# A spectral filter over 16 images: x held and moved in 16 rows of one channel block, two tiles projected between the batches, expansions in pairs from step 8

## The chip, the core and the metric

The kernel runs on one core of a Trainium2 chip. The metric is the device time of one execution in microseconds (us). Five engines work side by side and meet at semaphores: TensorE (PE, with its weight loads as PEld), VectorE (DVE), ScalarE (ACT), GpSimd (POOL, idle here) and SyncE (SP), which issues every transfer of this kernel into one queue that 16 DMA engines serve. TensorE runs at 2.4 GHz where the granted clock reads 1.00 and at 1.2 GHz where it reads 0.5.

## What is computed

x has the shape (16, 256, 128, 128) in float32: 16 images of 256 channels, 268 MB that must be read once and written once. The heart of the reference:

```python
x_proj = jnp.einsum('mc,bchw->bmhw', w_in, x)            # 256 channels to 16
fs = fftshift(fft2(x_proj, norm='ortho'))
mag_avg = jnp.abs(fs).mean(axis=1)
energy = segment_sum(mag_avg * high_mask, bin_idx, 180)  # per image, 180 angles
# smoothed, two peaks found; gain 1.2 near a peak, 0.8 elsewhere above the radius
x_enh = ifft2(ifftshift(fs * gain)).real
out = jnp.einsum('cm,bmhw->bchw', w_out, x_enh)          # 16 back to 256
return x + out
```

No output row of an image can be written before all its rows have been read, because the gain hangs on the whole spectrum. The kernel therefore keeps each image in on-chip memory from its load to its store.

## The kernel before

The 16 images are 16 batches. A **tile** is 8 image rows of all 256 channels; with two channel blocks k of 128 channels (one per partition) a tile is two **halves** of 128 partitions x 4 KB, 512 KiB each. `x_slots` has 23 slots, each a tile with both halves: 16 for the batch in work and 7 (`SPARE`) for the next. The slots are a ring: tile t of a batch takes the slot of the tile that came 23 earlier, so t = 7 to 15 take those of tiles 0 to 8 of the batch before, and wait (`slot_free`) until its store has landed.

Work goes round in a period per batch, with three stages on the compute engines:

- **The pause.** When all 16 tiles are projected, `transform` makes the spectrum (PE L534, L543), `sum_modes` and `sum_bins` the energies, and VectorE's `direct` finds the peaks and scales the spectrum (L789 to L831, a chain of small steps). Beside it PE projects the first `AHEAD` = 3 tiles of the next batch (`project` L421, ScalarE's copy L612, `turn_tile` L439). Then `back` (L583) turns the spectrum back and `filter_rows` (L463) makes the first output rows.
- **The stream**, steps s = 0 to 12. Each step expands the old batch: `expand(e)` (L482, 8 calls of a matmul that run as 16) makes two halves in PSUM and VectorE adds both into x in place (`add`, L720, semaphore `added`). `ORDER` counts them: expansion 2i gives (tile 2i, k 0) and (tile 2i+1, k 0), expansion 2i+1 the same two tiles at k 1. From step 3 on a step also turns a tile and projects the tile s of the new batch. From tile 8 on VectorE folds each turned tile (`fold`, L713 and L714). `EXPANDS` says which expansions a step has: one in steps 0 to 8, two in steps 9, 10 and 11, the last in step 12. `WARM_BEFORE` puts 16 warming matmuls (L445) into step 8.
- **The tail.** Steps 13 to 15 project and turn what is left; step 16 turns tile 15, its fold ends, and L534 of the next pause begins. All of the last tiles' turns share PSUM bank 7, so a turn waits for the fold before it.

SyncE's queue for one period is written out by hand in program order: during the stream 4 half stores, then loads of halves of tiles 7 to 15 with 1.5 stores between two loads, up to 19 stores (`NEEDED`), with the last loads behind them; then the other 13 stores with the loads of the 7 spare tiles among them. A wait in this queue holds back everything behind it: a store waits for its add, a load for its slot.

Of the kernel before, what the change touches and what calls it, by code (L numbers as in the profile page):

```python
# [18 lines left out]
P = 128  # L19
# [41 lines left out]
LATE_HALVES = [(t, k) for t in range(SPARE, TILES) for k in range(NK)]  # L61
SPARE_HALVES = [(t, k) for t in range(SPARE) for k in range(NK)]
STORES_BETWEEN = 3
# [116 lines left out]
def spectral_filter(nc, x, w_in_t, w_out_t, mats, theta, bin_counts, reach, out):  # L180
# [4 lines left out]
    x_tiles = x.rearrange("b (k p) (t r) w -> b t p k (r w)", k=NK, r=ROWS)  # L185
    out_tiles = out.rearrange("b (k p) (t r) w -> b t p k (r w)", k=NK, r=ROWS)

    with ExitStack() as ctx:
# [6 lines left out]
        xs = sb("x_slots", [P, SLOTS, NK, ROWS * W])  # L195
# [78 lines left out]
        x_loaded = [[sem(f"x_loaded{s}_{k}") for k in range(NK)] for s in range(SLOTS)]  # L274
        slot_free = [[sem(f"slot_free{s}_{k}") for k in range(NK)] for s in range(SLOTS)]
# [29 lines left out]
        class Batch:  # L305
# [8 lines left out]
            def slot(self, t):  # L314
                return (TILES * self.number + t) % SLOTS

            def loads(self, t):
                return (TILES * self.number + t) // SLOTS + 1

            def freed(self, t):  # L320
                uses = (TILES * self.number + t) // SLOTS
                return 16 * uses
# [14 lines left out]
        def _(sp):  # L337
# [5 lines left out]
            def load(b, t, k):  # L343
                slot = b.slot(t)
                if b.freed(t) > 0:
                    sp.wait_ge(slot_free[slot][k], b.freed(t))
                sp.dma_start(xs[:, slot, k], x_tiles[b.number, t][:, k]).then_inc(x_loaded[slot][k], 16)

            def store(b, n):
                t, k = ORDER[n]  # L350
                slot = b.slot(t)
                sp.wait_ge(added, b.at(PAIRS, n + 1))
                sp.dma_start(out_tiles[b.number, t][:, k], xs[:, slot, k]).then_inc(slot_free[slot][k], 16)

            def step(b):

                if b.number == 0:
                    for t in range(TILES):  # L360
                        for k in range(NK):
                            load(b, t, k)
                        if t == BANDS:
# [503 lines left out]
```

## Time and profile before

| what | value |
|---|---|
| median of 3 runs (lowest to highest) | 1385.91 us (1383.92 to 1389.36) |
| the profiled execution | 1385.72 us, span 1383.9 us |
| mean granted clock of TensorE | 0.984 |
| busy: PE, PEld, DVE, ACT | 85%, 56%, 67%, 23% of the span |
| DMA, queue of SP | 97.9% of 16 engines' span |
| moved | 540.94 MB, 391 GB/s in the mean |
| x loads, out stores | 512 each, of 512 KB; 10.1 and 9.6 us from issue to landing |

The span holds a start (the first batch is loaded and projected, with nothing old to store), 15 equal periods, and an end (the last batch is expanded and stored). The busy shares are means over stages with different limits, so a change is read from the period: where the DMA rate sits at its highest, where it drops, and which wait ends last before each stage.

### The profile page before, as it was taken

What the parts mean: (1) busy time and instruction counts of PE and PEld (TensorE: products, weight loads), DVE (VectorE), ACT (ScalarE), POOL (GpSimd) and SP (SyncE); (2) the same over time, 40 slices, a digit from 0 to 9 for tenths busy, and PEclk for the clock granted to TensorE, in tenths of its full rate; (3) what the DMA queues carried; (4) which work ended last, traced back from release to release, by engine and by line L of the source; (5) the groups of instructions that cost most, each with busy time, mean ns of one, the idle gap of its engine ahead of it and who ended that gap; (6) DMA issues with size and microseconds to landing.
All of it is one profiled execution on the core that took longest, in us unless ns stands there. A gap on an engine that the chain in (4) does not pass through costs nothing.

```text
span 1383.9 us, 32120 instructions
## 1 busy us (share of the span) xinstructions
PE 1180.1 (85%) x13876; PEld 777.1 (56%) x13876; DVE 923.2 (67%) x1525; ACT 316.4 (23%) x833; POOL 0.2 (0%) x4
## 2 busy tenths in 40 slices
PE   7888888988898888888888898888888888889865
PEld 3564655655565564655656565554654646556553
DVE  0476685667758576685667757577585776766677
ACT  2221312222131221322222132221322213232210
POOL 0000000000000000000000000000000000000000
PEclk9999999999999999999999999999999999999998
DMA  9969999999999999999999999999999999999949
GB/s 360 395 231 415 399 410 412 392 415 394 416 409 401 411 394 413 397 410 408 390 406 393 416 399 389 398 381 414 408 390 395 391 414 406 403 412 396 414 176 363
DMA packets 148699, 540.94 MB, mean 391 GB/s; under 512 B 16848, under 2 KB 17232, under 8 KB 148432
## 3 DMA queue, kind: packets, MB, share of 16 engines
q1 hardware_dynamic: 148560, 538.89, 97.9%
q8 instruction: 111, 1.82, 0.5%
q14 instruction: 28, 0.23, 0.0%
HBM read 270.39 MB, written 268.44 MB: 389 GB/s over the span
## 4 chain that ended last, share of the span: by engine, by line
PE 47%; DMA 25%; DVE 20%; ACT 4%; issue 3%; SPq 1%; DVEq 0%
PE ps L482 14%; DMA x_slots<-in_x 12%; DMA out<-x_slots 12%; DVE x_slots L720 9%; PE ps L421 7%; PE ps L463 5%; PE ps L583 5%; PE ps L534 4%; PE ps L445 3%; PE ps L439 3%; PE ps L543 2%; ACT image L651 2%; DVE spectrum L836 2%; PE ps L554 1%; PE ps L566 1%
## 5 line engine op out<-in xcount | busy, mean ns | idle before, releaser
L720 DVE TENSOR_TENSOR x_slots<-ps,x_slots 128x1024 f32<-128x1024 f32 x512 | 604.0, 1219 | 159.5 <-PE ps L482 159.5
L482 PE MATMUL ps<-room,w_out_sb 32*128 32x256 f32 x4096 | 296.8, 402 | 105.9 <-DVE x_slots L720 104.8
L421 PE MATMUL ps<-x_slots,w_in_sb 128*32 128x256 f32 x4096 | 288.9, 390 | 30.3 <-DMA x_slots<-in_x 28.8
L482 PEld LDWEIGHTS ps<-room,w_out_sb 32*128 32x128 f32 x4096 | 195.2, 185 | 193.5 <-issue 187.8
L612 ACT COPY projected<-ps 128x256 f32<-128x256 f32 x256 | 95.4, 372 | 423.3 <-PE ps L421 423.3
L421 PEld LDWEIGHTS ps<-x_slots,w_in_sb 128*32 128x32 f32 x4096 | 101.9, 109 | 141.1 <-DMA x_slots<-in_x 51.2
L445 PE MATMUL ps<-mats_sb 128*128 128x256 bf16 x1028 | 156.1, 279 | 4.3 <-DMA mats_sb<-in_mats 4.3
L463 PE MATMUL ps<-mats_sb,spectrum 128*128 128x128 f32 x1024 | 146.0, 286 | 4.6 <-DVE spectrum L836 4.6
L463 PEld LDWEIGHTS ps<-mats_sb,spectrum 128*128 128x128 f32 x1024 | 126.4, 194 | 32.3 <-issue 23.2
L713 DVE TENSOR_TENSOR image<-image,ps 128x128 f32<-128x128 f32 x128 | 50.5, 395 | 131.5 <-PE ps L439 131.4
L439 PE MATMUL ps<-mats_sb,projected 128*128 128x128 f32 x512 | 112.9, 303 | 20.1 <-ACT projected L612 17.6
L445 PEld LDWEIGHTS ps<-mats_sb 128*128 128x128 bf16 x1028 | 91.9, 100 | 60.9 <-issue 44.6
L625 ACT COPY room<-ps 128x256 f32<-128x256 f32 x128 | 47.7, 372 | 316.0 <-PE ps L463 316.0
L439 PEld LDWEIGHTS ps<-mats_sb,projected 128*128 128x128 f32 x512 | 51.8, 141 | 101.9 <-ACT projected L612 57.1
L743 DVE TENSOR_TENSOR image<-image 128x260 f32<-128x260 f32 x64 | 27.3, 427 | 97.1 <-ACT image L651 95.1
L618 ACT COPY image<-ps 128x128 f32<-128x128 f32 x128 | 49.7, 388 | 116.9 <-PE ps L439 116.9
L583 PE MATMUL ps<-mats_sb,spectrum 128*128 128x128 f32 x512 | 62.9, 282 | 13.0 <-DVE spectrum L831 13.0
L583 PEld LDWEIGHTS ps<-mats_sb,spectrum 128*128 128x128 f32 x512 | 59.9, 196 | 17.5 <-DVE spectrum L831 10.8
L534 PE MATMUL ps<-mats_sb,image 128*64 128x130 f32 x1024 | 61.0, 278 | 5.3 <-DVE image L714 5.3
L534 PEld LDWEIGHTS ps<-mats_sb,image 128*64 128x64 f32 x1024 | 57.1, 138 | 9.9 <-DVE image L714 9.9
L543 PE MATMUL ps<-image,mats_sb 128*128 128x260 f32 x256 | 61.1, 389 | 0.0
L543 PEld LDWEIGHTS ps<-image,mats_sb 128*128 128x128 f32 x256 | 46.8, 188 | 10.5 <-ACT image L646 2.8
(54 smaller groups left out, 547.2 us busy)
## 6 DMA issues: line engine op xcount, KB each, us to landing
x_slots<-in_x SPq DMA_DIRECT2D x512, 512.0 KB, 10.1
out<-x_slots SPq DMA_DIRECT2D x512, 512.0 KB, 9.6
bin_counts_sb<-in_bin_counts SPq DMA_DIRECT2D x1, 1150.5 KB, 16.8
mats_sb<-in_mats SPq DMA_DIRECT2D x1, 482.0 KB, 3.6
w_out_sb<-in_w_out_t SPq DMA_DIRECT2D x8, 16.0 KB, 10.1
theta_sb<-in_theta SPq DMA_DIRECT2D x1, 65.0 KB, 9.0
reach_sb<-in_reach SPq DMA_DIRECT2D x1, 65.0 KB, 11.0
w_in_sb<-in_w_in_t SPq DMA_DIRECT2D x1, 16.0 KB, 3.3
```

What stands on the lines that cost most here:

```text
L421: mm = nc.tensor.matmul(pj[BAND * j:BAND * j + BAND, :], w_in_sb[:, k, :], xs[:, b.slot(t), k, 2 * W * rows:2 * W * rows + 2 * W], start=( ...
L439: mm = nc.tensor.transpose(tr[:, to, :], pc[:, W * r:W * r + W], matrix["ident"])
L445: nc.tensor.matmul(ps[:, bank, 0:C], idle[:, 0:P], idle, start=True, stop=True, skip_group_check=True)
L463: mm = nc.tensor.matmul(yp[:, i, :], turned_rows[:, sine, half_block, rows, :], table, start=(sine == 0), stop=(sine == 1), skip_group_che ...
L482: mm = nc.tensor.matmul(expanded[n % 3][:, bank, columns], w_out_sb[rows, e, P * k:P * k + P], y_sb[block % 4][rows, :], start=True, stop= ...
L534: mm = nc.tensor.matmul(half[g][64 * d:64 * d + 64, m // 2, place], xt[:, MG * g + m, 64 * d:64 * d + 64], table, start=True, stop=True, t ...
L543: mm = nc.tensor.matmul(spec[g][:, c], matrix["fold"], half_done[:, MG * g:MG * g + MG, c, :], start=True, stop=True, skip_group_check=True)
L583: mm = nc.tensor.matmul(back_h[g][:, m, :], spectrum[:, MG * g + m, 1:1 + P], matrix["back_h"], start=True, stop=True, skip_group_check=True)
L612: nc.scalar.copy(pc[:], pj).then_inc(pc_copied, 1)
L618: nc.scalar.copy(rows, src).then_inc(xt_written, 1)
L713: nc.vector.tensor_tensor(lower, upper, late, ALU.subtract)
L720: nc.vector.tensor_tensor(rows, expanded[n % 3], rows, ALU.add).then_inc(added, 1)
```

## The change

1. **Slots and transfers.** A slot now holds a **unit**: 16 rows (two tiles) of one channel block, 128 partitions x 8 KB, 1 MiB. Unit 2i + k stands for tiles 2i and 2i+1 of block k. There are still 23 slots of the same size. Loads and stores move a whole unit in rows of 8 KB, with two exceptions: units 0 and 1 are stored in two halves each (`store_parts`), and the last two tiles are loaded as four halves (`load_late`, tile 14 first). One semaphore pair per slot takes the place of one per half.
2. **SyncE's order.** Two units of stores (4 half stores) first, then 1.5 unit stores per unit load, 9 unit stores (`NEEDED`) ahead of the four late half loads, then the other 7 with the spare units' loads among them.
3. **`AHEAD` is 2.** Tile 2 is projected in step 2 of the stream; 8 warming matmuls stand ahead of the two projections that stay in the pause.
4. **`EXPANDS`**: one expansion in steps 0 to 7, two in steps 8 to 11, none in step 12.

`project` now needs both units of its pair of tiles, except for tiles 14 and 15. The core of the diff:

```diff
-AHEAD = 3
+AHEAD = 2
-EXPANDS = [(s,) for s in range(9)] + [(9, 10), (11, 12), (13, 14), (15,), (), (), (), ()]
+EXPANDS = [(s,) for s in range(8)] + [(8, 9), (10, 11), (12, 13), (14, 15), (), (), (), (), ()]
-FIRST_STORES = 4
-STORES_PER_TILE = 3
-NEEDED = max(ADDED[t, k] for t in range(TILES - SPARE) for k in range(NK))
-STORES_BETWEEN = 3
+UNITS = TILES
+FIRST_STORES = 2
+NEEDED = UNITS - SPARE
+STORES_BETWEEN = 2
+def unit_of(t, k):
+    return NK * (t // 2) + k
+def store_parts(unit):
+    return 2 if unit < 2 else 1
...
-        xs = sb("x_slots", [P, SLOTS, NK, ROWS * W])
+        xs = sb("x_slots", [P, SLOTS, 2 * ROWS * W])
...
+            def load(b, unit):
+                slot = b.slot(unit)
+                if b.freed(unit) > 0:
+                    sp.wait_ge(slot_free[slot], b.freed(unit))
+                sp.dma_start(xs[:, slot], x_units[b.number, unit // NK, unit % NK]).then_inc(x_loaded[slot], 16)
...
-                    due = min(FIRST_STORES + STORES_PER_TILE * i // NK, NEEDED)
+                for unit in range(SPARE, UNITS - NK):
+                    due = min(FIRST_STORES + 3 * (unit - SPARE) // 2, NEEDED)
                     for n in range(issued, due):
                         store(b.before(), n)
                     issued = due
-                    load(b, t, k)
+                    load(b, unit)
+                assert issued == NEEDED
+                load_late(b)
...
-                    pe.wait_ge(x_loaded[b.slot(t)][k], b.loads(t) * 16)
+                    if t < TILES - 2:
+                        pe.wait_ge(x_loaded[b.slot(unit)], b.loads(unit) * 16)
+                    else:
+                        pe.wait_ge(late_loaded[t % 2][k], b.at(16, 16))
...
                 if b.number > 0:
+                    keep_warm(8)
                     for t in range(AHEAD):
```

SyncE's queue around the last loads of a batch, in the second stream; `added` is the count of adds, `slot_freeS_k` (before) and `slot_freeS` (after) say that the slot's old content has been stored. Before:

```order
L353 DMA out_0<-x_slots 128x1024 [waits added]
L347 DMA x_slots<-in_x 128x1024 [waits slot_free20_1]
L353 DMA out_0<-x_slots 128x1024 [waits added] x2
L347 DMA x_slots<-in_x 128x1024 [waits slot_free21_0]
L347 DMA x_slots<-in_x 128x1024 [waits slot_free21_1]
L347 DMA x_slots<-in_x 128x1024 [waits slot_free22_0]
L347 DMA x_slots<-in_x 128x1024 [waits slot_free22_1]
L347 DMA x_slots<-in_x 128x1024 [waits slot_free0_0]
L347 DMA x_slots<-in_x 128x1024 [waits slot_free0_1]
L347 DMA x_slots<-in_x 128x1024 [waits slot_free1_0]
L347 DMA x_slots<-in_x 128x1024 [waits slot_free1_1]
L353 DMA out_0<-x_slots 128x1024 [waits added] x2
```

After, at the same place:

```order
L381 DMA out_0<-x_slots 128x2048 [waits added] x2
L360 DMA x_slots<-in_x 128x2048 [waits slot_free20]
L381 DMA out_0<-x_slots 128x2048 [waits added]
L360 DMA x_slots<-in_x 128x2048 [waits slot_free21]
L360 DMA x_slots<-in_x 128x2048 [waits slot_free22]
L368 DMA x_slots<-in_x 128x1024 [waits slot_free0]
L368 DMA x_slots<-in_x 128x1024 [waits slot_free1]
L368 DMA x_slots<-in_x 128x1024 [waits slot_free0]
L368 DMA x_slots<-in_x 128x1024 [waits slot_free1]
L381 DMA out_0<-x_slots 128x2048 [waits added] x3
```

The last eight half loads before stand behind half stores; now two whole units and four halves do, and the last two pairs of them alternate between slots 0 and 1, behind one store fewer.

TensorE's order in step 8 of the stream (L439 and L471 turn a tile, L463 and L495 filter a block of rows, L445 and L477 warm, L421 and L453 project, L482 and L514 expand), before:

```order
L439 MATMUL ps<-mats_sb,projected 128x128 x2
L463 MATMUL ps<-mats_sb,spectrum 128x128 x4
L445 MATMUL ps<-mats_sb 128x256 x16
L421 MATMUL ps<-x_slots,w_in_sb 32x256 x8
L482 MATMUL ps<-room,w_out_sb 128x256 x8
```

After:

```order
L471 MATMUL ps<-mats_sb,projected 128x128 x2
L495 MATMUL ps<-mats_sb,spectrum 128x128 x4
L514 MATMUL ps<-room,w_out_sb 128x256 x8
L477 MATMUL ps<-mats_sb 128x256 x16
L453 MATMUL ps<-x_slots,w_in_sb 32x256 x8
L514 MATMUL ps<-room,w_out_sb 128x256 x8
```

A second expansion of 8 matmuls has come in ahead of the 16 warming ones, so that the next step's expansion starts later and finds four adds done rather than two.

## Rows read from the trace of the kernel before

**Rows 1.** The page: rate in 40 slices; the queue's share.

```profile
GB/s 360 395 231 415 399 410 412 392 415 394 416 409 401 411 394 413 397 410 408 390 406 393 416 399 389 398 381 414 408 390 395 391 414 406 403 412 396 414 176 363
...
q1 hardware_dynamic: 148560, 538.89, 97.9%
```

**Rows 2.** Busy time by stretch: us, engines' busy, granted clock, DMA share, GB/s.

```profile
684.00:708.00 24.00, 19.91 (x250) 13.21 (x250) 19.88 (x22) 3.37 (x9) 0.00 (x0) 1.00 1.03 417
...
664.00:676.00 12.00, 9.58 (x125) 6.56 (x127) 11.01 (x10) 2.17 (x6) 0.00 (x0) 1.00 0.95 343
...
52.70:1307.20 1254.50, 1088.62 (x12945) 718.50 (x12945) 864.14 (x1426) 295.55 (x780) 0.00 (x0) 0.99 1.00 398
...
203.00:286.00 83.00, 72.45 (x850) 47.92 (x853) 56.79 (x95) 19.35 (x52) 0.00 (x0) 0.98 1.02 405
...
1116.00:1199.00 83.00, 72.47 (x853) 47.85 (x855) 56.43 (x95) 19.72 (x52) 0.00 (x0) 0.98 1.02 406
```

**Rows 3.** The chain that ended last, 570 to 720 us: start, us, what.

```profile
579.76 1.24 DVE x_slots L720
...
612.24 10.01 DMA out<-x_slots
622.26 10.57 DMA x_slots<-in_x
632.88 0.68 PE ps L421 x8
...
635.23 3.77 PE ps L534 x64
...
663.23 1.24 DVE x_slots L720
```

**Rows 4.** PE in time order: the first and the last of 16 transforms.

```profile
52.66 0.55 PE L534 MATMUL ps<-mats_sb,image 128*64 128x130 f32 x6 [0.45 <-DVE image L714]
...
1307.20 1.00 PE L534 MATMUL ps<-mats_sb,image 128*64 128x130 f32 x14 [0.35 <-DVE image L714]
```

**Rows 5.** VectorE's adds in time order: steps 4, 5, 8, 9; then 11, 12.

```profile
673.40 2.35 DVE L720 TENSOR_TENSOR x_slots<-ps,x_slots 128x1024 f32<-128x1024 f32 x2 [0.19 <-PE ps L482]
676.75 2.36 DVE L720 TENSOR_TENSOR x_slots<-ps,x_slots 128x1024 f32<-128x1024 f32 x2 [0.99 <-PE ps L482]
...
685.18 2.36 DVE L720 TENSOR_TENSOR x_slots<-ps,x_slots 128x1024 f32<-128x1024 f32 x2 [0.18 <-PE ps L482]
690.28 1.23 DVE L720 TENSOR_TENSOR x_slots<-ps,x_slots 128x1024 f32<-128x1024 f32 x1 [2.75 <-PE ps L482]
...
618.24 1.23 DVE L720 TENSOR_TENSOR x_slots<-ps,x_slots 128x1024 f32<-128x1024 f32 x1 [0.50 <-PE ps L482]
...
623.64 1.23 DVE L720 TENSOR_TENSOR x_slots<-ps,x_slots 128x1024 f32<-128x1024 f32 x1 [0.18 <-PE ps L482]
```

**Rows 6.** A tail in time order: step 12's add, turns 12, 13, 15, transform.

```profile
292.42 1.23 DVE L720 TENSOR_TENSOR x_slots<-ps,x_slots 128x1024 f32<-128x1024 f32 x1 [0.18 <-PE ps L482]
...
294.34 0.41 PE L439 MATMUL ps<-mats_sb,projected 128*128 128x128 f32 x2 [0.58 <-ACT projected L612]
...
296.25 0.44 PE L439 MATMUL ps<-mats_sb,projected 128*128 128x128 f32 x2
...
300.88 0.44 PE L439 MATMUL ps<-mats_sb,projected 128*128 128x128 f32 x2
...
302.11 1.11 PE L534 MATMUL ps<-mats_sb,image 128*64 128x130 f32 x16 [0.35 <-DVE image L714]
```

**Rows 7.** PE at the end of the pause: the back transform and its wait.

```profile
655.20 3.84 PE L583 MATMUL ps<-mats_sb,spectrum 128*128 128x128 f32 x32 [0.44 <-DVE spectrum L831]
```

**Rows 8.** DMA packets in two stretches: 48 to 49.5, then 30 to 45 us.

```profile
DMA packets 80, 0.63 MB, mean 419 GB/s; under 512 B 4, under 2 KB 4, under 8 KB 18
...
DMA packets 1683, 6.13 MB, mean 409 GB/s; under 512 B 190, under 2 KB 190, under 8 KB 1682
```

**Rows 9.** The page: the expansion's group (busy, mean ns; idle before).

```profile
L482 PE MATMUL ps<-room,w_out_sb 32*128 32x256 f32 x4096 | 296.8, 402 | 105.9 <-DVE x_slots L720 104.8
```

More of the change, by code:

```diff
@@ L312, in at, with slot, loads, freed @@
                 return per_batch * self.number + n
[L314 to L322, printed above, removed]
+            def slot(self, unit):
+                return (UNITS * self.number + unit) % SLOTS
+            def loads(self, unit):
+                use = UNITS * self.number + unit
+                return sum(u % UNITS < UNITS - NK for u in range(use % SLOTS, use + 1, SLOTS))
+            def freed(self, unit):
+                use = UNITS * self.number + unit
+                return sum(16 * store_parts(u % UNITS) for u in range(use % SLOTS, use, SLOTS))
             def before(self):
@@ L355, in step @@
             def step(b):
                 if b.number == 0:
-                    for t in range(TILES):
-                        for k in range(NK):
-                            load(b, t, k)
-                        if t == BANDS:
+                    for unit in range(UNITS - NK):
+                        load(b, unit)
+                        if unit == BANDS:
                             sp.wait_ge(cleared, 2)
@@ L379, in step @@
                     issued = due
-                    load(b, t, k)
+                    load(b, unit)
+                assert issued == NEEDED
+                load_late(b)
                 spare = 0
-                for n in range(issued, PAIRS):
-                    store(b.before(), n)
-                    if b.number + 1 < B:
-                        t, k = SPARE_HALVES[spare]
-                        if n >= ADDED[TILES - SPARE + t, k] - 1 + STORES_BETWEEN:
-                            load(b.after(), t, k)
-                            spare += 1
+                for unit in range(NEEDED, UNITS):
+                    store(b.before(), unit)
+                    if b.number + 1 < B and unit - NEEDED >= STORES_BETWEEN:
+                        load(b.after(), spare)
+                        spare += 1
                 if b.number + 1 < B:
-                    for t, k in SPARE_HALVES[spare:]:
-                        load(b.after(), t, k)
+                    for unit in range(spare, SPARE):
+                        load(b.after(), unit)
             batches(step)
-            for n in range(PAIRS):
-                store(Batch(B - 1), n)
+            for unit in range(UNITS):
+                store(Batch(B - 1), unit)
             for slot in range(SLOTS):
-                total = len(range(slot, B * TILES, SLOTS))
-                for k in range(NK):
-                    sp.wait_ge(slot_free[slot][k], 16 * total)
+                total = sum(store_parts(u % UNITS) for u in range(slot, B * UNITS, SLOTS))
+                sp.wait_ge(slot_free[slot], 16 * total)
         @block.tensor
@@ L421, in project @@
                         mm = nc.tensor.matmul(pj[BAND * j:BAND * j + BAND, :], w_in_sb[:, k, :],
-                                              xs[:, b.slot(t), k, 2 * W * rows:2 * W * rows + 2 * W],
+                                              xs[:, b.slot(unit), first + 2 * W * rows:first + 2 * W * rows + 2 * W],
                                               start=(k == 0), stop=(k == NK - 1),
@@ L718, in add @@
                     t, k = ORDER[n]
[L719 removed]
+                    rows = xs[:, old.slot(unit_of(t, k)), part_of(t)].rearrange("p (i n) -> p i n", i=2)
                     nc.vector.tensor_tensor(rows, expanded[n % 3], rows, ALU.add).then_inc(added, 1)
```

49 lines of the change are left out of this document (29 added, 20 removed).

## The prediction

> **What bounds the kernel now.** I read the slices of the page first: outside the ends the rate stays near 400 GB/s and SP's queue fills 97.9% of the DMA engines' span [rows 1], so the transfers are the first suspect. Then the windows, which say what the engines can do and where they don't: 417 GB/s in the undisturbed part of a stream, 343 GB/s in the 12 us that begin with the first adds at 663.23, and 398 over all 15 periods [rows 2]. A period is (1307.20 - 52.66) / 15 = 83.6 us [rows 4]. It moves 32 MiB, 33.55 MB, which at 417 GB/s is 80.5 us; the other 3.1 us are loss, and 12 x (417 - 343) / 417 = 2.1 us of it lies in that one stretch.
>
> Third the chain that ended last, which says how the transfers reach the compute engines [rows 3]. From the first add (579.76) it runs through the stream on PE and DVE until 612.24; then it is a store that frees a slot (10.0 us), the last late load into that slot (10.6 us), the projection of tile 15 at 632.88, the transform at 635.23, and 28.0 us of pause to the next first add (663.23). So the period is 53.1 us from the first add to the landing of the last load, 2.35 us to the transform, and 28.0 us of pause: 83.5.
>
> Fourth, how far behind the compute engines are. First add to the add of step 12 is 623.64 - 579.76 = 43.9 us [rows 3, 5]. From there the turn of tile 12 comes 1.92 us later, turns can follow at 1.91 us, and the transform 1.23 us after the last turn: 1.92 + 3 x 1.91 + 1.23 = 8.9 us where nothing waits for a load [rows 6]. With the pause that is **28.0 + 43.9 + 8.9 = 80.8 us** of compute. DMA leads by 2.8 us, no more. Whatever the transfers gain beyond that is lost.
>
> **The change part by part.**
>
> *Rows of 8 KB.* 28 of the 32 MiB of a period now move in rows of 8 KB, the 4 first half stores and 4 late half loads in rows of 4 KB as before. No x transfer of the trace has such rows. The nearest row is the load of the count table in rows of 9204 bytes: 419 GB/s where it makes up nearly all of a stretch, against 409 for x loads in rows of 4 KB [rows 8], a factor of 1.024. The other end is no gain at all: 417 GB/s for the mix of loads and stores [rows 2] may already be the most there is. Below that, a loss, I can't exclude (see the third rival). I take 1.024, since it is the only measured long row: 1/8 + 7/8 / 1.024 = 0.9795 of the time, and 80.5 becomes 78.9 us.
>
> The Trainium skill ("DMA: Bandwidth & Descriptors", section "Why small descriptors are slow (HBM only)") puts the fixed cost of a packet at about 3 cycles of 32 bytes each. That would be 131 against 128 cycles for 4 KB and 259 against 256 for 8 KB, a gain of 1.1% on those rows, less than half of mine; by it alone this term would be 0.8 us per period and the forecast some 10 us longer. The step between the two rows of the trace is larger than the page's, so I keep the trace's.
>
> *One half store fewer ahead of the last load.* Before, 19 half stores and 18 half loads lie between the first add and the last landing; now 9 unit stores and 9 units of loads, 18 MiB in all. That takes off 0.5 MiB, 0.524 MB at 417 GB/s: **1.26 us**. With 18.87 MB at 0.9795 of their 45.3 us another **0.93 us**. The first add to the last landing becomes 53.1 - 1.26 - 0.93 = 50.9, and the period by this chain 50.9 + 2.35 + 28.0 = **81.3 us**. The slot of the very last load hangs on unit 8, whose adds end in step 8, where they ended in step 9 before; this gives 3 us more room and puts nothing late.
>
> *Pause.* One projection, turn and ScalarE copy leave it, 8 warming matmuls come. PE waits 0.44 us for VectorE's scaling at its end [rows 7], so VectorE's chain sets the pause: I cost both edits at **nothing**. If that cover were gone the gain would be the same nothing, since VectorE's steps don't change.
>
> *Stream.* Tile 2's projection makes step 2 one with a projection and a block of rows: 3.35 us, as steps 4 to 5 (673.40 to 676.75 [rows 5]), where a step without is 2.54; **+0.8**. Queued behind it is the expansion of step 3, for which VectorE waits. Step 8 gains one expansion ahead of the warming matmuls, 16 matmuls or 296.8 / 256 = 1.16 us [rows 9]; 5.10 us (685.18 to 690.28 [rows 5]) become 6.25. Steps 9 and 10 cost 5.4 each, as 618.24 to 623.64 [rows 5]: four adds and a fold. After step 11 has taken 5.4 the tail starts with a fold instead of adds, 8.9 - 1.1 = 7.8 us for four tiles. Sum from the first add: 21.95 + 0.8 + 6.25 + 3 x 5.4 + 7.8 = 53.0, against 43.9 + 8.9 = 52.8. The compute period is then **81.0 us**: the earlier pairs pay for the tile that left the pause, and no more.
>
> *Coarser waits.* Tile 12 now needs units 12 and 13, both whole; tile 10 needs 10 and 11. I followed SP's order from the first add at 2.46 us per MiB, with the 2 us that DMA has lost by then and 1.5 us to land: unit 11 lands at 37.5, tile 10 is wanted at 36.8; unit 13 at 44.9, tile 12 is wanted at 44.0. Both are late by less than 1 us and PE idles as long there anyway, waiting for adds. I cost it at 0 to 1 us per period.
>
> *Queue behind the waits.* Load 7 now waits until both halves of unit 0 have landed. Behind it stand store 2 and all that follows. When it is released, the second half of unit 1 still has 1 us to run, so the engines should just not run dry.
>
> *Ends.* The first batch's load gains 2.4% on 7/8 of some 36 us, 0.8 us. The very last store is 1 MiB instead of half: +1.3 us.
>
> **The sum.** Chain 81.3, compute 81.0, and the bytes alone 78.9 + 3.1 of loss = 82.0 if all the loss stays, 81.0 if a third goes. Three limits so near each other add up a little: I take 81.6, a gain of 2.0 per period, 30.0 us. With compute this close, drops of the granted clock are no longer hidden. They show in 5 of the 14 whole windows, clock 0.98 [rows 2], or 3.3 us at half clock with at most 1.7 us lost each; I take 2 us in all. Against the profiled execution: 1385.7 - 30.0 - 0.8 + 1.3 + 2 = **1358 us**. That execution lies within 0.2 us of the median, so no correction.
>
> **The rivals.**
>
> *8 KB rows are no faster.* Speaks for it: 417 GB/s is already more than the 409 of the pure loads. Then only the 1.26 us of ordering are left, less what clock and ends cost: 15 x 1.26 = 19, so **1368 us**.
>
> *Compute takes over.* The pair rule at tiles 10 and 12 costs its full 1 us and the clock drops lie open: a period of 82.5, 15 x 1.1 = 17, so **1370 us**. For it: the margins above. Against it: PE's idle time in those steps.
>
> *The start of the stream gets worse: slower.* The place is SP's queue behind load 7, in the stretch that runs at 343 GB/s today. Only adds feed it, now in steps of 1 MiB, and a load must wait for a whole unit to land. If the engines run dry there for one unit (2.5 us) and the stretch loses twice what it does (another 2.1), the last landing is 4.6 us later: 85.9 us per period and **1421 us**. It decides from 2.3 us of extra delay on (83.6 - 81.3). Against it: a queue that has 2 to 5 us of work by my count from the second load on.
>
> *The change does less than it says* would be 8 KB rows that go out as two of 4 KB each; that is the first rival with its price.
>
> **How the numbers follow.** Forecast (1345 to 1364) 0.50; rows no faster 0.18; compute takes over 0.14; slower start 0.11; all limits lower than I think, under 1345, 0.07. The floor is compute: 15 x (83.6 - 81.0) = 39, so 1346, and a little less if a step is cheaper. A range of 1343 to 1383 holds all but the slow case and a part of the extremes. Bound for telling a difference: 0.5%, 7 us. Faster by more than that 0.77, within it 0.11, slower 0.12.
>
> **What would show it.** Right: x packets of 8 KB; a rate above 417 GB/s (near 425) in the middle of the stream; first add to transform near 53, pause 28.0; waits of L453 for loads gone at tiles 13 to 15. Wrong: 417 or less there (first rival); waits for loads at tiles 10 or 12 (second); a stretch behind the first adds under 343 GB/s with SP waiting in load 7 (third).

## The result: 1.2% slower, and the profile after

| | before | after |
|---|---|---|
| median of 4 runs (lowest to highest) | 1384.91 us (1379.63 to 1389.36) | **1401.4 us** (1399.28 to 1405.45) |
| ratio, 95% interval | | 1.0124 (1.008 to 1.0169) |
| the profiled execution, its span | 1385.72, 1383.9 us | 1399.28, 1397.5 us |
| mean granted clock | 0.984 | 0.971 |

The forecast was 1358 us with a range of 1343 to 1383: wrong in sign, and outside the range. The page of the changed kernel (rate, the queue's share, the groups of the projection and of the back transform), to be read against [rows 1]:

```profile
GB/s 384 365 236 419 392 415 407 370 378 363 423 418 390 421 382 424 368 400 402 378 417 384 411 421 378 412 388 424 399 400 423 384 423 399 402 389 370 404 139 380
...
q1 hardware_dynamic: 84048, 538.86, 95.3%
...
L453 PE MATMUL ps<-x_slots,w_in_sb 128*32 128x256 f32 x4096 | 285.6, 392 | 40.9 <-DMA x_slots<-in_x 39.8
...
L615 PE MATMUL ps<-mats_sb,spectrum 128*128 128x128 f32 x512 | 73.9, 313 | 28.8 <-DVE spectrum L864 28.8
```

The same two groups of the kernel before:

```profile
L421 PE MATMUL ps<-x_slots,w_in_sb 128*32 128x256 f32 x4096 | 288.9, 390 | 30.3 <-DMA x_slots<-in_x 28.8
...
L583 PE MATMUL ps<-mats_sb,spectrum 128*128 128x128 f32 x512 | 62.9, 282 | 13.0 <-DVE spectrum L831 13.0
```

The back transform takes 11 us longer in all, and PE stands still 16 us more ahead of it.

The queue's 97.9% of 1383.9 us are 1354.8 us of work and 29 us of idle time. Now 95.3% of 1397.5 are 1331.8 us of work and 66 us of idle time. The DMA engines do the same bytes in **23 us less, and stand still 37 us more**. The rows of 8 KB gave what was hoped; it was given back as idle time, and 14 us more.

The windows, in the order of [rows 2]: mid-stream, the 12 us from the first adds on (673.26 here, 663.23 before), four us within them, and the 15 periods.

```profile
694.00:718.00 24.00, 18.08 (x224) 11.74 (x220) 18.31 (x21) 3.06 (x9) 0.00 (x0) 1.00 1.01 423
...
674.00:686.00 12.00, 10.25 (x135) 6.73 (x134) 10.62 (x10) 2.66 (x7) 0.00 (x0) 1.00 0.89 316
...
681.20:685.20 4.00, 3.96 (x52) 2.53 (x44) 3.49 (x3) 1.17 (x3) 0.00 (x0) 1.00 0.76 210
...
53.00:1320.00 1267.00, 1109.96 (x13080) 745.19 (x13080) 866.38 (x1426) 295.75 (x780) 0.00 (x0) 0.98 0.97 394
```

423 against 417 GB/s where nothing disturbs, 316 against 343 behind the first adds. The same four us of the kernel before (8.0 to 12.0 after its first add) ran at 328:

```profile
671.20:675.20 4.00, 3.60 (x50) 2.46 (x46) 3.81 (x4) 1.13 (x3) 0.00 (x0) 1.00 0.97 328
```

SP's queue there, after (first add 673.26), then before (first add 663.23):

```profile
674.51 4.00 SPq L377 DMA_DIRECT2D out<-x_slots  x4
681.26 0.34 SPq L360 DMA_DIRECT2D x_slots<-in_x  x1
681.64 0.43 SPq L381 DMA_DIRECT2D out<-x_slots  x1
```

```profile
664.49 4.00 SPq L353 DMA_DIRECT2D out<-x_slots  x4
668.53 0.46 SPq L347 DMA_DIRECT2D x_slots<-in_x  x1
```

Load 7 waits for a whole unit to land and goes out 8.0 us after the first add; before, the first late load went out after 5.3 us. This is the latest of the 15 periods: in the mean it is 6.5 us, and 5.4 before. The DMA share of the four us from 681.20 is 0.76: what was queued ahead of it was done.

The chain that ended last, over the same stretch as [rows 3] and one period on:

```profile
590.12 1.24 DVE x_slots L753
...
612.88 11.86 DMA out<-x_slots
624.76 12.32 DMA x_slots<-in_x
638.69 1.04 PE ps L453 x16
640.62 1.05 PE ps L453 x16
642.55 1.05 PE ps L453 x16
645.26 3.77 PE ps L566 x64
...
673.26 1.24 DVE x_slots L753
```

Before, the last late load ended the chain: tile 15 was projected and 2.35 us later came the transform. Now unit 13 as a whole lands at 637.1, 47.0 us after the first add, and tiles 12 to 15 all follow it: 8.2 us to the transform. The waits of PE for loads in the next period show the places:

```profile
702.53 0.64 PE L453 MATMUL ps<-x_slots,w_in_sb 128*32 128x256 f32 x8 [1.74 <-DMA x_slots<-in_x]
714.74 0.64 PE L453 MATMUL ps<-x_slots,w_in_sb 128*32 128x256 f32 x8 [1.98 <-DMA x_slots<-in_x]
722.19 0.64 PE L453 MATMUL ps<-x_slots,w_in_sb 128*32 128x256 f32 x8 [0.69 <-DMA x_slots<-in_x]
```

These are the second blocks of tiles 8, 10 and 12, at 29.3, 41.5 and 48.9 us after the first add. Tile 10 waits in 13 of the 15 periods, tile 12 in 11, tile 8 in two; tiles 13 to 15 wait no more.

The granted clock falls in two places that lengthen a period. One is in the pause. The back transform at 580.46 took 5.47 us, the next one 3.85:

```profile
576.86 1.07 PE L453 MATMUL ps<-x_slots,w_in_sb 128*32 128x256 f32 x16
...
578.42 0.44 PE L471 MATMUL ps<-mats_sb,projected 128*128 128x128 f32 x2 [0.17 <-ACT projected L645]
578.70 0.27 PE L477 MATMUL ps<-mats_sb 128*128 128x256 bf16 x1
580.46 5.47 PE L615 MATMUL ps<-mats_sb,spectrum 128*128 128x128 f32 x32 [1.50 <-DVE spectrum L864]
```

```profile
580.40:586.00 5.60, 5.54 (x35) 5.50 (x36) 1.82 (x5) 0.04 (x1) 0.00 (x0) 0.70 1.01 420
665.20:669.10 3.90, 3.87 (x34) 3.85 (x35) 1.75 (x3) 0.00 (x0) 0.00 (x0) 1.00 1.01 420
```

The mean granted clock of the first is 0.70, so a part of it ran at 1.2 GHz. PE now stands still for 1.50 us ahead of it, where it waited 0.44 us before [rows 7]. The pause (first L566 of a batch to its first add) is 29.6 us in 6 of 15 periods and 28.0 in the others; before it was over 28.5 us once.

The other place is in the stream, behind a wait for a load. In the period that ends with this pause tile 10 waits 2.05 us, and soon after it PE runs at half clock for 10.2 us:

```profile
542.35 0.64 PE L453 MATMUL ps<-x_slots,w_in_sb 128*32 128x256 f32 x8 [2.05 <-DMA x_slots<-in_x]
...
550.72 1.94 PE L453 MATMUL ps<-x_slots,w_in_sb 128*32 128x256 f32 x16
...
560.50 3.77 PE L566 MATMUL ps<-mats_sb,image 128*64 128x130 f32 x64 [0.35 <-DVE image L747]
```

```profile
543.70:553.90 10.20, 8.94 (x69) 3.77 (x65) 6.04 (x9) 0.74 (x2) 0.00 (x0) 0.50 1.01 420
```

A projection takes 1.94 us there and 1.07 at full clock. Unit 13 has landed at 549.7, and the transform comes 10.8 us later instead of 8.2. This happens in 4 of the 15 periods (9.5 to 10.8 us); in the other eleven it is 8.1 to 8.2. The kernel before has three shorter falls in the last part of its stream (3.4 us each), in periods whose longest wait for a load is 1.3 to 1.7 us.

The first and the last transform, to be read against [rows 4]:

```profile
52.99 3.77 PE L566 MATMUL ps<-mats_sb,image 128*64 128x130 f32 x64 [0.45 <-DVE image L747]
...
1320.01 3.77 PE L566 MATMUL ps<-mats_sb,image 128*64 128x130 f32 x64 [0.34 <-DVE image L747]
```

1267.02 / 15 = 84.47 us per period against 83.64: 12.5 us in all; the start is 0.3 us longer and the end 0.8 us.

The packets of the trace, summed over 15 periods in steps of four us from the first add, give the mean rate in GB/s at the start, in mid-stream and in the pause (56 to 64 us, where the last late half has landed and the loads of the spare units join the last stores), and how long the packets took beyond their usual time (159 ns for 4 KB, 309 ns for 8 KB), in us per period. The last column is the mean busy time of a DMA engine and the mean period from first add to first add, in us. e11, e17 and the others are told of below.

```
                        0-4  4-8  8-12 12-16 | 20-24 | 56-60 60-64 | slow packets | DMA busy, period
before                  337  360  334  407   | 415   | 367   410   | 2.29         | 83.5, 83.7
after                   315  356  281  386   | 421   | 379   399   | 3.20         | 82.2, 84.7
e11 tiles, new schedule 348  363  323  402   | 414   | 377   412   | 2.33         | 83.6, 83.8
e17 units, rows 4 KB    345  366  225  381   | 414   | 390   385   | 3.00         | 84.2, 84.9
e18 units, rows 8 KB    341  372  234  363   | 424   | 377   379   | 3.37         | 82.4, 84.8
e9 first loads halved   342  367  279  394   | 425   | 366   375   | 3.71         | 82.9, 84.7
e5 units 10-13 halved   373  385  222  332   | 424   | 395   332   | 3.98         | 83.3, 85.3
```

From 24 to 40 us the mean rate is 416 GB/s before and 425 after. Against it the start loses (79 + 56 + 82 + 9) x 4 / 416 = 2.2 us before and (110 + 69 + 144 + 39) x 4 / 425 = **3.4 us** after.

### The profile page after: what moved, and what is told of

The parts are those of the page before. It is cut to its first block, busy times and chain, and to the rows that moved or that the text cites. A ratio compares the mean times of both kernels' runs of the same rounds, so it can differ in the third digit from the quotient of the medians.

```text
span 1397.5 us, 31915 instructions
## 1 busy us (share of the span) xinstructions
PE 1200.5 (86%) x14011; PEld 803.5 (57%) x14011; DVE 925.5 (66%) x1525; ACT 316.7 (23%) x833; POOL 0.2 (0%) x4
## 3 DMA queue, kind: packets, MB, share of 16 engines
q1 hardware_dynamic: 84048, 538.86, 95.3%
## 4 chain that ended last, share of the span: by engine, by line
PE 43%; DMA 30%; DVE 19%; ACT 5%; issue 2%; SPq 1%; DVEq 0%
DMA out<-x_slots 17%; DMA x_slots<-in_x 13%; PE ps L514 10%; PE ps L453 9%; DVE x_slots L753 7%; PE ps L615 5%; PE ps L566 4%; PE ps L495 3%; PE ps L471 3%; PE ps L575 2%; ACT image L684 2%; ACT projected L645 2%; PE ps L477 2%; DVE spectrum L869 1%; PE ps L586 1%
## 5 line engine op out<-in xcount | busy, mean ns | idle before, releaser
L514 PE MATMUL ps<-room,w_out_sb 32*128 32x256 f32 x4096 | 300.5, 407 | 73.6 <-DVE x_slots L753 65.8
L453 PE MATMUL ps<-x_slots,w_in_sb 128*32 128x256 f32 x4096 | 285.6, 392 | 40.9 <-DMA x_slots<-in_x 39.8
L514 PEld LDWEIGHTS ps<-room,w_out_sb 32*128 32x128 f32 x4096 | 197.2, 187 | 160.8 <-issue 154.8
L453 PEld LDWEIGHTS ps<-x_slots,w_in_sb 128*32 128x32 f32 x4096 | 104.5, 110 | 148.9 <-DMA x_slots<-in_x 54.9
L477 PE MATMUL ps<-mats_sb 128*128 128x256 bf16 x1163 | 172.3, 277 | 4.2 <-DMA mats_sb<-in_mats 4.2
L495 PE MATMUL ps<-mats_sb,spectrum 128*128 128x128 f32 x1024 | 142.1, 282 | 4.6 <-DVE spectrum L869 4.6
L477 PEld LDWEIGHTS ps<-mats_sb 128*128 128x128 bf16 x1163 | 103.2, 99 | 66.9 <-issue 49.4
L495 PEld LDWEIGHTS ps<-mats_sb,spectrum 128*128 128x128 f32 x1024 | 125.8, 193 | 22.0 <-issue 12.9
L471 PE MATMUL ps<-mats_sb,projected 128*128 128x128 f32 x512 | 114.1, 305 | 18.2 <-ACT projected L645 14.8
L471 PEld LDWEIGHTS ps<-mats_sb,projected 128*128 128x128 f32 x512 | 52.1, 143 | 101.6 <-ACT projected L645 56.0
L615 PE MATMUL ps<-mats_sb,spectrum 128*128 128x128 f32 x512 | 73.9, 313 | 28.8 <-DVE spectrum L864 28.8
L615 PEld LDWEIGHTS ps<-mats_sb,spectrum 128*128 128x128 f32 x512 | 70.9, 226 | 33.3 <-DVE spectrum L864 26.6
L566 PE MATMUL ps<-mats_sb,image 128*64 128x130 f32 x1024 | 60.3, 276 | 5.6 <-DVE image L747 5.6
L566 PEld LDWEIGHTS ps<-mats_sb,image 128*64 128x64 f32 x1024 | 56.4, 137 | 10.1 <-DVE image L747 10.1
```

The costliest lines, as they stand in the source:

```text
L453: mm = nc.tensor.matmul(pj[BAND * j:BAND * j + BAND, :], w_in_sb[:, k, :], xs[:, b.slot(unit), first + 2 * W * rows:first + 2 * W * rows + ...
L471: mm = nc.tensor.transpose(tr[:, to, :], pc[:, W * r:W * r + W], matrix["ident"])
L477: nc.tensor.matmul(ps[:, bank, 0:C], idle[:, 0:P], idle, start=True, stop=True, skip_group_check=True)
L495: mm = nc.tensor.matmul(yp[:, i, :], turned_rows[:, sine, half_block, rows, :], table, start=(sine == 0), stop=(sine == 1), skip_group_che ...
L514: mm = nc.tensor.matmul(expanded[n % 3][:, bank, columns], w_out_sb[rows, e, P * k:P * k + P], y_sb[block % 4][rows, :], start=True, stop= ...
L566: mm = nc.tensor.matmul(half[g][64 * d:64 * d + 64, m // 2, place], xt[:, MG * g + m, 64 * d:64 * d + 64], table, start=True, stop=True, t ...
```

## The experiments

In every call the kernel before ran beside, at 1384.1 to 1385.6 us; ratios are against it, in brackets their 95% interval.

**Which part costs.** Transfers alone (the changed kernel with the old schedule of the compute engines), schedule alone, one edit to the pause, and AHEAD 3. The first diff is e4; e1 has the old EXPANDS besides. The second is e3, ahead of the back transform.

```diff
-AHEAD = 2
+AHEAD = 3
...
-                    keep_warm(8)
```
```diff
-                    keep_warm(1)
+                    keep_warm(16)
```

e2 is the kernel before with AHEAD 2, keep_warm(8) and the new EXPANDS.

> Units of 16 rows and SyncE's new order, with the old schedule (AHEAD 3, no warming ahead of the pause's projections, one expansion in steps 0 to 8). Theory W (the loss is the wait of tiles 10 and 12 for a whole pair of units, 1.0 to 2.7 us between their two halves of the projection in the changed kernel): these waits stay, since tile 10 is wanted at 36.3 us after the first add here against 36.9; the pause is 28.0 us, and the time is about 1390 us, most of the loss still there. Theory K (the loss is the granted clock, which falls in the pause before the back transform, six pauses of 29.6 us instead of 28.0): no such pauses and 1386 us or less. If transfers gain what was forecast and the schedule spoils it: 1365 us.

> The kernel before with AHEAD 2, 8 warming matmuls ahead of the two projections and expansions in twos from step 8; slots and transfers as before. Theory K: the pauses of 29.6 us come with it, about 1395 us. Theory W: no wait at tiles 10 and 12, since each half is its own transfer; the DMA bound is unchanged and the time stays at 1385 us, or a few us less, since the adds that free the last slots end a step earlier.

> The changed kernel with 16 warming matmuls instead of 1 between the last projection of the pause and the back transform, so that PE does not idle 1.5 us there. Theory K: pauses of 28.0 us throughout, 6 x 1.6 = 10 us less, about 1391 us. Theory W: the pauses may shorten, but each lost us only moves the wait for the loads, so 1398 us or more.

> The changed kernel with AHEAD 3 and without the 8 warming matmuls; expansions in twos from step 8 and the transfers stay. Tile 2's projection fills the pause again. Theory K: 10 us less from the pauses. By the compute sum another 0.8 us per period goes from step 2, which theory W expects to come back as a longer wait at tile 10: 1390 us with waits of 2.8 us at tile 10. Without W: 1378 us.

Measured: e1 1466.99 us, 1.0585 [1.0552, 1.0619]; e2 1389.14, 1.003 [1.0015, 1.0045]; e3 1388.31 (1381.59 to 1401.19 in 10 runs), 1.0045 [1.0011, 1.0078]; e4 1464.34, 1.0583 [1.0535, 1.0631].

e1 and e4 show what AHEAD 2 is for. With units, tile 2 of the next batch needs units 2 and 3 in the pause, and the second is not there. PE in e4, with the transform ahead of it:

```profile
585.08 3.77 PE L566 MATMUL ps<-mats_sb,image 128*64 128x130 f32 x64 [0.35 <-DVE image L746]
...
609.24 1.08 PE L453 MATMUL ps<-x_slots,w_in_sb 128*32 128x256 f32 x8 [4.31 <-DMA x_slots<-in_x]
...
618.51 1.16 PE L495 MATMUL ps<-mats_sb,spectrum 128*128 128x128 f32 x8 [0.29 <-DVE spectrum L868]
```

The filter starts 33.4 us after the transform, where the changed kernel takes 587.31 - 560.50 = 26.8 in a long pause and 25.2 in a short one (670.45 - 645.26). So the transfers alone can't be had without that part of the schedule, and e1 can't be added to e2. The schedule alone costs 4.8 us, not the nothing that I had given it; e11 below says why. In e2, too, 7 of 15 pauses are long, and the back transform (its line there is 583) is slow:

```profile
L583 PE MATMUL ps<-mats_sb,spectrum 128*128 128x128 f32 x512 | 74.9, 315 | 28.8 <-DVE spectrum L832 28.8
```

**Is it the clock?** The changed kernel once more and e3's once more, on one chip in one call.

> The changed kernel itself, as the reference for this call. 1400 us, five to seven pauses of 29.6 us.

> e3's kernel again, beside the changed one on the same chip, since e3's ten runs lay between 1382 and 1401 us and the eight variants built on it ran in other calls. Theory K (the granted clock in the pause): 10 us under e13, about 1389 us. If e3's gain was chance: within 4 us of e13, and then the variants e5 to e10 must be read against 1400 us.

Measured: e13 1405.15 us, 1.0145 [1.0122, 1.0167]; e14 1395.45 (1381.52 to 1402.36 in 12 runs), 1.0051 [1.0023, 1.0078]. Sixteen warming matmuls take **9.7 us** off. PE ahead of the back transform in e14, with the windows of its clock behind it:

```profile
578.97 1.91 PE L477 MATMUL ps<-mats_sb 128*128 128x256 bf16 x16
580.74 3.84 PE L615 MATMUL ps<-mats_sb,spectrum 128*128 128x128 f32 x32
```

```profile
580.70:584.60 3.90, 3.90 (x36) 3.84 (x35) 1.76 (x3) 0.00 (x0) 0.00 (x0) 1.00 1.02 426
```

No idle time, clock 1.00, and 15 of 15 pauses at 28.0 us; in e13 ten were 29.6. 10 x 1.6 = 16 us is more than the 9.7 gained; a longer pause may let the late transfers catch up, which no run here shows by itself.

The gap in the pause is filled, but the falls in the stream stay. In e14's trace half clock begins 39.7 to 41.7 us after the first add, about when tile 10's wait ends, in 10 of 15 periods, and the transform comes 9.2 us after unit 13 in the mean instead of 8.2. The trace of e3 has 4 such periods and that of e18, the same kernel once more, 7. e11, the same schedule without units, has none, and e5, which loads units 10 to 13 in halves, has two there and four elsewhere in the stream. Over the 28 runs of e3's kernel (e3, e14, e18) time and clock go together: the five shortest (1381.5 to 1385.3 us) have a mean granted clock of 0.977 to 0.989, the five longest (1401.2 to 1409.5) one of 0.953 to 0.967. That part of their scatter comes from these falls is likely; what decides in which period the clock falls is open.

**Is it the size of the transfers?** All on e3's kernel: e5 loads units 10 to 13 as tile halves (with their own semaphores, as the late ones), e6 units 8 and 9 too, e7 stores every unit in halves, e8 moves every unit as two transfers with rows of 4 KB under the same waits.

```diff
+SPLIT = (5, 6, 7)          # e5; e6: (4, 5, 6, 7): pairs loaded as four halves
-    return 2 if unit < 2 else 1
+    return 2               # e7: each half store waits for its own tile's adds
```
```diff
-                sp.dma_start(xs[:, slot], x_units[...]).then_inc(x_loaded[slot], 16)
+                for t in (0, 1):                     # e8; its stores likewise
+                    sp.dma_start(xs[:, slot, part_of(t)], x_units[...][:, part_of(t)]).then_inc(x_loaded[slot], 16)
```

> Base for this call is e3 (1388 us; pauses all 28.0 us; between the two halves of their projections tile 10 waits 1.0 to 2.5 us in 14 of 15 batches, tile 12 about 1 us in 10 of them). Here units 10 to 13 are loaded as halves, tile by tile, as the last pair is, so that tile 10 needs 1 MiB less to have landed; all stores and the other loads stay in units. Theory W: the waits at tiles 10 and 12 go, and with them 1.5 us or more per period: 1388 - 22 = 1366 us. Rival D (the DMA queue as a whole is the bound, because the stretch after the first adds runs at about 260 to 290 GB/s where it ran at 304 to 330): the wait moves to tiles 12 to 15, as in the kernel before, and the time stays within 5 us of e3.

> As e5_split_10_12, with units 8 and 9 as halves too. Theory W: e5's time or 1 to 3 us less, since tile 8 waits up to 2 us in two or three batches only. Rival D: no difference, or slightly slower, as 4 of 32 MiB more move in rows of 4 KB.

> e3 with every unit stored as two halves, each as soon as its own adds are done; loads in units. Rival D: the engines no longer wait for the second add of a unit, the stretch after the first adds is filled better, and the time falls by up to 15 x 1.1 = 16 us; against it stand rows of 4 KB on the store side, 2.4% of 12 MiB, 0.7 us per period. Theory W: the loads that tile 10 waits for come no earlier, the time stays or rises: 1388 to 1395 us.

> e3 with each unit moved by two transfers of 512 KB in rows of 4 KB, issued one behind the other, both awaited where the unit was: the units, the waits and the order are those of e3, the rows those of the kernel before. If the rows of 8 KB gain what their packets show (309 ns against 2 x 159 = 318, 2.8% on 28 of 32 MiB), this costs 2 us per period wherever DMA is waited for: 1388 + 20 to 30 us. If the row length doesn't matter to the end: 1388 us.

Measured: e5 1412.74 us, 1.0211 [1.0186, 1.0236]; e6 1421.2, 1.0287 [1.0245, 1.033]; e7 1398.8, 1.0095 [1.0062, 1.0127]; e8 1405.97, 1.0165 [1.0137, 1.0193].

My theory that the waits at tiles 10 and 12 set the loss fell with e5: its waits come mostly at tiles 12 to 15, and the time rose. Its rival's forecast, a time within 5 us of e3, missed too. (e5 changes more than the size: 4 of 32 MiB more move in rows of 4 KB, and half of unit 10 goes behind two more unit stores.) Its waits are many and short, 64 of 0.6 us (first row), where the changed kernel has 22 of 1.5 us (second row); both over 120 to 1300 us:

```profile
PE ps L469 <- DMA x_slots<-in_x: 37.6, 64, 3.3
```

```profile
PE ps L453 <- DMA x_slots<-in_x: 32.0, 22, 3.4
```

The end of e5's stream is again that of the kernel before, tile 15 as soon as its last half lands and the transform 2.35 us later:

```profile
731.46 0.64 PE L469 MATMUL ps<-x_slots,w_in_sb 128*32 128x256 f32 x8 [0.34 <-DMA x_slots<-in_x]
733.81 3.77 PE L582 MATMUL ps<-mats_sb,image 128*64 128x130 f32 x64 [0.35 <-DVE image L763]
```

So the waits were where late loads show, not what makes them late: the last half lands at 54.7 us in the mean, against 52.8 in e14, and the table has e5 with the lowest rates from 8 to 16 us (222 and 332 GB/s) and the most time in slow packets. Load 7 goes out 8.4 us after the first add there, against 6.9 in e14 (means). Its mean clock, 0.977 to 0.982, is among the highest of the kernels with units, so the clock is not what it lost. Finer stores (e7) gave nothing that the scatter of these kernels would show.

**Can the start be mended?** On e3's kernel: e9 loads units 7 and 8 in halves, each as soon as the half store of its place has landed; e10 issues the loads sooner among the stores; e12 has the old EXPANDS. e11 is e2's kernel (tiles, new schedule) with 16 warming matmuls at the end of the pause.

```diff
-                    due = min(FIRST_STORES + 3 * (unit - SPARE) // 2, NEEDED)
+                    due = (2, 3, 5, 6, 7, 8, 9)[unit - SPARE]      # e10
```

> e3 with units 7 and 8 (the first two loads of the stream) issued as two halves, each as soon as the half store that frees its part of the slot has landed, as the kernel before did; nothing else moves. In the changed kernel the first load is issued 8.0 us after the first add, against 5.3 before, and the engines run dry for 1.3 us before it. Theory S (the start of the stream is starved by waiting for whole units): that gap closes, the first 16 us move what they did before, and the period falls by about 1 us: 1388 - 12 = 1376 us. Theory W: the late landing of units 11 and 13 is a matter of what stands ahead of them in the queue; the gap is made good there anyway: 1386 to 1390 us.

> e3 with the loads of units 11, 12 and 13 moved one or two unit stores forward in SyncE's queue (stores ahead of loads 7 to 13: 2, 3, 5, 6, 7, 8, 9 instead of 2, 3, 5, 6, 8, 9, 9). Unit 11 then lands 2.4 us earlier. Theory W: the wait at tile 10 goes, tile 12's stays since 9 unit stores stand ahead of unit 13 as before; the period falls by 0 to 1 us, 1375 to 1388 us. Rival D (DMA as a whole is the bound): waits move, the time stays at 1388 us.

> The kernel before, transfers untouched, with AHEAD 2, the new expansions and 8 + 16 warming matmuls in the pause: e2 with e3's mending. Theory K: e2's seven pauses of 29.6 us become 28.0: 1389 - 10 = 1379 us, 5 us under the kernel before, which is what the new steps are worth by themselves. If the pauses' clock is only shifted elsewhere: 1385 to 1389 us.

> e3 with the old expansions (one in steps 0 to 8, twos in 9 to 11, the last in 12); transfers, AHEAD 2 and warming as in e3. By the compute sum tile 12 is wanted about 0.3 us later and the tail is one tile shorter, the stream longer: 28.0 + 53.4 = 81.4 us of compute. If the earlier pairs are worth what e11 shows with the old transfers: 1393 us. If the whole period hangs on the landing of unit 13, which itself waits for the add of unit 8, no difference: 1388 us.

Measured: e9 1401.16 us, 1.0144 [1.0093, 1.0195]; e10 1404.42, 1.012 [1.0087, 1.0152]; e11 **1383.21**, 0.9985 [0.9972, 0.9999]; e12 1400.57, 1.0112 [1.0088, 1.0136].

e9 starts somewhat better, with 3.0 us lost in the first 16 us where the traces of e3's kernel have 3.1 to 3.6, but it has more slow packets, and its period stays at 84.7. e10 starts no better (246 and 358 GB/s from 8 to 16 us), and its waits gather at tile 12 (12 of 15 periods). The four runs of e12 lie within the 28 us over which e3's kernel scatters, so what the expansions in pairs are worth there can't be told from them; its waits moved to tiles 8 and 10. e11 is the best of all: the schedule with the gap in the pause filled is no slower than the kernel before, and at most 0.3% faster. All of the loss that is left therefore comes with the units and their order in the queue, the falls of the clock in the stream included; no run tries that order with tiles.

**Is it the compute engines?** Both schedules without traffic. e15 is e3's kernel and e16 the kernel before; after the first 46 units or tiles (nearly three batches) each load moves 16 numbers per partition, and every store does from the start, so most of the output is not written. The compute work is whole.

```diff
-                sp.dma_start(out_tiles[b.number, t][:, k], xs[:, slot, k]).then_inc(slot_free[slot][k], 16)
+                sp.dma_start(out_tiles[b.number, t][:, k, 0:16], xs[:, slot, k, 0:16]).then_inc(slot_free[slot][k], 16)
```

> e3's kernel with nearly all traffic taken away: from the third use of a slot on a load moves 16 numbers per partition instead of 2048, and every store moves 16, so that the output is left mostly unwritten. All waits, the order of the queue and the work of the compute engines stay. It measures the compute period that the prediction summed to 81.0 us, of which 52.9 from the first add to the transform. If the sum is right: 81.0, and the 2.5 to 3.5 us per period above it in e3 are DMA's. If compute itself is the bound: 83 us or more.

> The kernel before with its traffic taken away in the same way. The prediction summed its compute period to 80.8 us. If that holds, the two schedules are worth the same to within 0.3 us and the change had no compute to win.

Measured: e15 1348.43 us, 0.974 [0.9715, 0.9765]; e16 1342.77, 0.9699 [0.9673, 0.9725]. Two transforms in a row of e16 and of e15:

```profile
51.89 3.77 PE L535 MATMUL ps<-mats_sb,image 128*64 128x130 f32 x64 [0.46 <-DVE image L715]
...
132.67 3.77 PE L535 MATMUL ps<-mats_sb,image 128*64 128x130 f32 x64 [0.35 <-DVE image L715]
```

```profile
53.73 3.77 PE L571 MATMUL ps<-mats_sb,image 128*64 128x130 f32 x64 [0.45 <-DVE image L752]
...
134.55 3.77 PE L571 MATMUL ps<-mats_sb,image 128*64 128x130 f32 x64 [0.35 <-DVE image L752]
```

80.8 us in both, e15 with five or six periods of 82 to 82.5 where the clock falls in the stream, e16 with three. The compute engines could do a period in 81 us; the changed kernel takes 84.5. The rest is waiting for transfers, and the clock that falls in and behind such idle time.

**What are rows of 8 KB worth?** e8's and e3's kernels again, on one chip.

> The changed kernel with the 16 warming matmuls ahead of the back transform, and every unit moved as two transfers of 512 KB in rows of 4 KB on the same semaphores and in the same order: only the row length differs from the kernel sent beside it. If the longer row is worth what its packets show (309 ns for 8 KB against 159 ns for 4 KB, 2.8%), this kernel takes 1403 to 1410 us and is 10 us or more above its partner. If the difference seen before came from the chip or the call, both lie within 4 us of each other.

> The same kernel with rows of 8 KB. Scattered before between 1381 and 1402 us, medians 1388 and 1395. If rows of 8 KB are what sets it apart from its partner, its median is again 1386 to 1397 us; if the call or the chip did, it is 1400 or more, within 4 us of the partner.

Measured: e17 1405.33 us (1404.31 to 1410.49), 1.0161 [1.014, 1.0182]; e18 1398.15 (1389.97 to 1409.52 in 6 runs), 1.0103 [1.0059, 1.0148]. 7 us apart where I had expected 10 or more, with intervals that overlap: e18 scatters widely. All 28 runs of the kernel with 8 KB rows have a mean of 1393.5 us, the 9 with 4 KB rows 1406.6. These come from different chips, but the kernel before differed by only 1.5 us between their calls. So the longer row gains; that it is worth 7 to 13 us is the best reading, not a close one. The queue's share of 16 engines, of e17 and then of e18:

```profile
q1 hardware_dynamic: 148560, 538.89, 97.4%
```

```profile
q1 hardware_dynamic: 84048, 538.86, 95.5%
```

1367.0 and 1335.0 us of work: 32 us less for a time that is 7 us shorter.

## Why the prediction was wrong, step by step

**Rows of 8 KB: right.** Packets of 8 KB took 309 ns in the median, those of 4 KB 159 ns, a factor of 2 x 159 / 309 = 1.029, and the rate in mid-stream is 425 GB/s. I had taken 1.024. The fixed cost per packet that the Trainium skill gives ("DMA: Bandwidth & Descriptors", section "Why small descriptors are slow (HBM only)") makes it 1.011, as an estimate from its 3 cycles; the measurement decides. Of the 0.93 us per period that I let reach the last landing, 14 us in all, 7 to 13 arrive. (The 0.93 took 7/8 of the 18 MiB ahead of the last landing as long rows; it is 14 of 18, which makes it 0.82.)

**Compute of a period, 80.8 and 81.0: right** at full clock, as e16 and e15 show. The added work of the schedule was not what the gain ran into.

**"I cost both edits at nothing": wrong, 10 us.** VectorE's chain did set the end of the pause, and its steps did not change. But the reason given was about time, and the price came by the clock: with one projection gone PE stands still 1.50 us ahead of the back transform, parts of it run at 1.2 GHz, and the pause grows to 29.6 us. The wait of 0.44 us in [rows 7] was read as slack; it was all the idle time there. e13 and e14 give 9.7 us, 0.65 per period.

**Start of the stream, "with the 2 us that DMA has lost by then": under-sized.** It lost 3.4 us of rate. "The engines should just not run dry" failed: I had the release of load 7 at the moment when another us of work was left; it went out 1.1 us later than before in the mean (6.5 for 5.4 us), and the rate from 8 to 12 us is 281 GB/s for 334, with a DMA share of 0.76 in the period shown. The first four us are weaker too (315 against 337 GB/s), but this goes with the long pauses and not with the units: it is 305 in e2 (tiles, 7 long pauses), and with the gap filled 348 in e11 (tiles), 345 in e17 and 341 in e18 (units).

**"I cost it at 0 to 1 us per period": mis-sized.** I had unit 13 landing at 44.9 us; it lands at 47.2 in the mean. In eleven of the 15 periods the transform comes 8.1 to 8.2 us behind it, set by tiles 12 to 15. The late halves behind the unit have all landed 5.0 us after it there and need 2.35 us to the transform, 7.35 in all: the whole unit costs 0.8 us more than the bytes behind it. In the other four periods the clock falls behind a wait, and the transform comes 9.5 to 10.8 us after the unit. The forecast had PE idle there "anyway" and gave the clock 2 us in all; it did not join the two.

The sum then, read from the trace of the changed kernel: the last late half lands at 52.4 us in the mean where 50.9 was forecast, +1.5, of which 1.2 is what the start loses more (3.4 for 2.2). From there to the transform it is 3.4 us for 2.35, +1.05, of which 0.8 is the whole unit and the rest the clock in the stream. The pauses add 0.65. 81.3 + 1.5 + 1.05 + 0.65 = 84.5, against 84.47 measured. These are readings of one trace; by an experiment only the 0.65 is shown (e13 and e14), and e5 and e9, made to win back the unit and the start, lost elsewhere. The forecast's gain of 1.26 us for a half store fewer can't be seen by itself: with rows of 4 KB and the gap in the pause filled, the units cost (1405.3 - 1383.2) / 15 = 1.5 us per period where I had them at -1.26 plus 0 to 1.

**Of the rivals** none had the result. "Compute takes over" named the place, tiles 10 and 12, and the falls of the clock that lie open there, but let the transfers come in time. "The start gets worse" named the mechanism and the sign with too large a price, 4.6 us instead of 1.2 and what the whole unit adds. Both happened at once, with the long pauses on top; I had priced them one by one and never added them.

**What stays open.** In every kernel the packets are slow for some us where loads join stores (4 to 16 us), and again in the pause where the spare loads join the last stores. The time so lost per period is 2.3 us for tiles (before, e11), 2.9 to 3.9 in the traces of the changed kernel and of e3's (3.20 and 3.94 in two traces of the same changed kernel), and 4.0 and 4.4 for e5 and e6. It goes along with the period, but no run here shows what slows the packets, nor why units make it worse. Nor does one part the size of a unit from the new order of the queue. e3's kernel scatters over 28 us and the kernel before over 10; in e3's kernel the clock goes along with that, and what starts its falls is not known.

## What to carry to other kernels

In this kernel, whose transfers and compute engines are within 4% of each other, faster transfers gained nothing because the waits on them lost their slack: a transfer of twice the size lands later as a whole, frees its place later, and feeds an empty queue later, each at about a microsecond. And a wait for a load is an idle stretch of TensorE, behind which its clock can fall. Add such terms up before taking the likeliest single one. And where work leaves an engine in a pause, ask what its clock does next: fill the gap before a step on the critical path.

## What was not expected of the hardware

PE idle for 1.50 us between short bursts was followed by half clock in the back transform in 6 of 15 pauses of one run and 10 of 15 of another, and in none with 16 small matmuls in the gap. From about the end of a wait of 1.6 to 3.4 us for a load, in the middle of a busy stream, TensorE ran at half clock for up to 13.7 us, in 3 to 10 of 15 periods in the traces of the changed kernel and of e3's. An 8 KB packet takes 2.8% less time than two of 4 KB (309 for 318 ns). The rate falls from 425 to between 220 and 315 GB/s for four us as loads join stores, in the kernels with units; a part of that is slow packets. And splitting loads to remove waits cost 19 us in e5 and 28 in e6, against the mean of e3's kernel.
